# One-hots of every fourth column of the order by destination made on ScalarE, and the columns split anew

**Profiler page.** How to read it: one execution, slowest core, us unless ns; L and a number is a source line. 1 busy time by engine, 2 the same in 40 slices (tenths; PEclk the granted TensorE clock), 3 DMA queues, 4 the chain that set the end, 5 groups by cost and what they waited for, 6 DMA issues and landing times. The chain is left out here.

```text
span 7129.4 us, 103812 instructions
## 1 busy us (share of the span) xinstructions
PE 4887.0 (69%) x24002; PEld 3751.7 (53%) x24003; DVE 4048.9 (57%) x13015; ACT 1357.5 (19%) x4594; POOL 3666.8 (51%) x4192
## 2 busy tenths in 40 slices
PE   5757886967888798749975554754444444668865
PEld 3116775636666677548863433643333333448854
DVE  7866664058999899750125553254444443666532
ACT  0000002133333222222220003220010002331111
POOL 3657773026666577501136776527757771770023
PEclk6876776989999899969987777865555555765587
DMA  0003333336666544115543331012221111110045
GB/s 29 2 19 105 104 105 74 105 101 200 210 211 212 140 128 128 47 35 192 194 147 102 104 105 28 15 36 52 53 41 28 26 26 24 8 8 0 0 153 170
DMA packets 333064, 617.83 MB, mean 87 GB/s; under 512 B 98778, under 2 KB 217499, under 8 KB 322672
## 3 DMA queue, kind: packets, MB, share of 16 engines
q0 software_dynamic: 154032, 314.79, 17.8%
q1 hardware_dynamic: 178620, 301.32, 12.9%
q10 hardware_dynamic: 260, 0.02, 0.0%
HBM read 506.86 MB, written 109.00 MB: 86 GB/s over the span
## 5 line engine op out<-in xcount | busy, mean ns | idle before, releaser
L752 PE MATMUL sum_ps<-sum_rows,sum_oh 128*125 128x256 f32 x1760 | 719.8, 540 | 372.9 <-DMA sum_rows<-z,sum_idx_s 247.3
L752 PEld LDWEIGHTS sum_ps<-sum_rows,sum_oh 128*125 128x125 f32 x1760 | 402.5, 258 | 483.3 <-issue 311.9
L247 POOL DMA_INDIRECT sorted_by_src<-graph_by_src_records,graph_by_src_row x416 | 427.7, 1028 | 296.7 <-issue 125.2
L1210 DVE TENSOR_REDUCE scores_top<-scores_ps 125x8 f32<-125x1024 f32 x440 | 534.6, 1217 | 45.8 <-PE scores_ps L1284 20.9
L616 POOL DMA_INDIRECT sum3a_rows<-z,sum3a_idx_s x440 | 417.1, 948 | 263.4 <-issue 133.2
L1098 POOL DMA_INDIRECT scores_rows<-kv,scores_idx_s x440 | 419.5, 953 | 255.7 <-issue 193.9
L616 POOL DMA_INDIRECT sum3b_rows<-z2t,sum3b_idx_s x440 | 416.1, 946 | 191.0 <-issue 126.5
L616 POOL DMA_INDIRECT sum_rows<-z,sum_idx_s x440 | 417.5, 949 | 157.0 <-issue 127.3
L616 POOL DMA_INDIRECT sum_rows<-y,sum_idx_s x440 | 417.0, 948 | 145.3 <-issue 118.8
L1280 PE MATMUL scores_ps<-scores_far,scores_away 128*125 128x512 bf16 x880 | 349.0, 397 | 144.0 <-DVE scores_top L1210 142.3
L752 PE MATMUL sum3b_ps<-sum3b_rows,sum3b_oh 128*125 128x64 f32 x880 | 211.7, 421 | 330.6 <-DMA sum3b_rows<-z2t,sum3b_idx_s 303.8
(11 more groups left out here) (650 smaller groups left out, 11919.1 us busy)
## 6 DMA issues: line engine op xcount, KB each, us to landing
net1r_w<-in_L_ffn_W SPq DMA_DIRECT2D x64, 1024.0 KB
v_sorted<-scores_rows SPq DMA_DIRECT2D x110, 512.0 KB, 4.8
att_rows<-v_sorted SPq DMA_DIRECT2D x110, 512.0 KB
net_w<-in_L_ffn_W SPq DMA_DIRECT2D x60, 512.0 KB
net_w<-in_L_ffn_w SPq DMA_DIRECT2D x16, 1024.0 KB
out<-net1r_y SPq DMA_DIRECT2D x32, 256.0 KB
out<-net_y SPq DMA_DIRECT2D x28, 256.0 KB
sum_rows<-y,sum_idx_s POOLq DMA_INDIRECT x440, 2.8
```

Source lines behind the costliest of these rows:

```text
L247: pool.indirect_dma_start(table.sorted_d, bass.IndirectOffsetOnAxis(ap=table.row[:, n:n + 1], axis=0), table.records[:, n * FIELDS:(n + 1) ...
L752: ins = nc.tensor.matmul(ps[st.slot % 2][:, u * 256:u * 256 + width], oh[st.slot][:, u * 128:u * 128 + P], rows[st.slot][:, u * width:(u + ...
L1210: V.tensor_reduce(top[st.slot % 2][:, u * heads:(u + 1) * heads], ps[u % 2][:].rearrange("p (h e) -> p h e", e=EC), AX.X, ALU.max).then_in ...
```

**Old kernel.**

| | before |
|---|---|
| time, median of 3 runs (lowest to highest) | 7130.37 us (7130.19 to 7131.95) |
| the profiled execution's own time | 7131.22 us |
| its span | 7129.4 us |
| VectorE busy in 300 to 340 us of the span | 40.00 of 40.00 us |
| TensorE busy in 300 to 340 us | 31.60 us, 117 matmuls |
| GpSimd busy in 300 to 340 us | 31.16 us |
| ScalarE busy in 300 to 340 us | 0.00 us |
| granted TensorE clock, 243 to 250 us | 0.60 of full speed |
| granted TensorE clock, 250 to 432 us | 1.00 |

**Computes.**

```python
def _scatter_add(tgt, idx, src, axis=0):
    return tgt.at[idx].add(src)
...
    x = x + _L0_gnn_ref(_layernorm(x, axis=-1), L0_gnn_W_neigh, L0_gnn_W_self, L0_gnn_b_self, src, dst)
...
    x = x + _L3_ffn_ref(_layernorm(x, axis=-1)[None], ...)[0]
    return x
```

**Change tried.** ORDER_AT goes from 270 to 292: 292 columns go by one-hots and 124 by scatters. Of the 292, every fourth (73) is made by ScalarE, in rings of four buffers of their own, and the other 219 by VectorE as before, in rings of eight. ScalarE makes a one-hot by squaring the distance (chunk minus the column of numbers, and lane minus the column of numbers) and taking the rectifier of 1 minus the square, or, scaled, of the value minus the value times the square; that is five activations a column. VectorE makes two negated copies of the scale factors for it, ahead of its own one-hots. TensorE takes the columns in their order.

```diff
-def permute(nc, kit, name, other_i, places, table, split):
+def permute(nc, c, kit, name, other_i, places, table, split):
...
+    thirds = [n for n in range(split) if n % 4 == 3]
+    turn_of = {n: k for k, n in enumerate(thirds)}
+    rank_of = {n: k for k, n in enumerate(n for n in range(split) if n % 4 != 3)}
...
+        which_a = [s.sb(f"which_a{k}", [128, chunks], F16) for k in range(4)]
+        left_a = [s.sb(f"left_a{k}", [128, 256], F16) for k in range(4)]
+        far_chunk = [s.sb(f"far_chunk{k}", [128, chunks]) for k in range(2)]
+        far_lane = [s.sb(f"far_lane{k}", [128, 128]) for k in range(2)]
+        minus = [s.sb(f"minus{k}", [128, cols]) for k in range(2)]
...
                 for n in range(split):
-                    pe.wait_ge(hot, n + 1)
+                    if n in turn_of:
+                        pe.wait_ge(hot_a, turn_of[n] + 1)
+                        lhs, rhs, sem = left_a[turn_of[n] % 4], which_a[turn_of[n] % 4], used_a
+                    else:
+                        pe.wait_ge(hot, rank_of[n] + 1)
+                        lhs, rhs, sem = left[rank_of[n] % RINGS], which[rank_of[n] % RINGS], used
                     for k in range(2):
...
+            @block.scalar
+            def _(act):
+                act.wait_ge(turned, 2)
+                away_first, away_second = minus
+
+                def measure(k):
+                    at = slice(thirds[k], thirds[k] + 1)
+                    nc.scalar.activation(far_chunk[k % 2][:], kit["chunk"][:, 0:chunks], ACT.Square, bias=places.chunk[:, at],
+                                         scale=-1.0)
+                    nc.scalar.activation(far_lane[k % 2][:], c["iota"][:], ACT.Square, bias=places.lane[:, at], scale=-1.0
+                                         ).then_inc(measured, 1)
+
+                measure(0)
+                for k, n in enumerate(thirds):
+                    at = slice(n, n + 1)
+                    if k > 0:
+                        act.wait_ge(hot_a, k)
+                    if k + 1 < len(thirds):
+                        measure(k + 1)
+                    if k >= 4:
+                        act.wait_ge(used_a, k - 3)
+                    act.wait_ge(measured, k + 1)
+                    nc.scalar.activation(which_a[k % 4][:], far_chunk[k % 2][:], ACT.Relu, bias=c["ones"][:, 0:1], scale=-1.0)
+                    nc.scalar.activation(left_a[k % 4][:, 0:128], far_lane[k % 2][:], ACT.Relu, bias=first[:, at],
+                                         scale=away_first[:, at])
+                    nc.scalar.activation(left_a[k % 4][:, 128:256], far_lane[k % 2][:], ACT.Relu, bias=second[:, at],
+                                         scale=away_second[:, at]).then_inc(hot_a, 1)
...
                 V.tensor_copy(row[:], row_f[:]).then_inc(placed, 1)
+                for to, given in zip(minus, (first, second)):
+                    V.tensor_scalar(to[:, 0:split], given[:, 0:split], -1.0, None, ALU.mult).then_inc(turned, 1)
                 step(V.memset(table.rec[:], 1.0))
                 for n in range(split):
-                    if n >= RINGS:
-                        dve.wait_ge(used, n - RINGS + 1)
+                    if n in turn_of:
+                        continue
+                    r = rank_of[n]
+                    if r >= RINGS:
+                        dve.wait_ge(used, r - RINGS + 1)
...
-                dve.wait_ge(used, split)
+                dve.wait_ge(used, len(rank_of))
+                dve.wait_ge(used_a, len(thirds))
...
-ORDER_AT = 270
+ORDER_AT = 292
```

More of the change, by code:

```diff
@@ L470, in permute @@
         placed, landed, fetched = s.sem("placed"), s.sem("landed"), s.sem("fetched")
+        which_a = [s.sb(f"which_a{k}", [128, chunks], F16) for k in range(4)]
[3 more added lines that the diff above has]
+        minus = [s.sb(f"minus{k}", [128, cols]) for k in range(2)]
+        turned, measured, hot_a, used_a = (s.sem(n) for n in ("turned", "measured", "hot_a", "used_a"))
         sent = [s.sem(f"sent{g}") for g in range(FLIGHTS)]
@@ L502, in _ @@
                 for n in range(split):
-                    pe.wait_ge(hot, n + 1)
-                    for k in range(2):
-                        ins = nc.tensor.matmul(ps[k][:, 0:chunks], left[n % RINGS][:, k * 128:(k + 1) * 128],
-                                               which[n % RINGS][:], start=(n == 0), stop=(n == split - 1))
-                    ins.then_inc(used, 1)
+                    if n in turn_of:
[4 more added lines that the diff above has]
+                        lhs, rhs, sem = left[rank_of[n] % RINGS], which[rank_of[n] % RINGS], used
@@ new lines, in _ @@
+                    for k in range(2):
+                        ins = nc.tensor.matmul(ps[k][:, 0:chunks], lhs[:, k * 128:(k + 1) * 128], rhs[:],
+                                               start=(n == 0), stop=(n == split - 1))
+                    ins.then_inc(sem, 1)
+            @block.scalar
[23 more added lines that the diff above has]
+                                         scale=away_second[:, at]).then_inc(hot_a, 1)
@@ L529, in _ @@
                 V.tensor_copy(row[:], row_f[:]).then_inc(placed, 1)
+                for to, given in zip(minus, (first, second)):
+                    V.tensor_scalar(to[:, 0:split], given[:, 0:split], -1.0, None, ALU.mult).then_inc(turned, 1)
                 step(V.memset(table.rec[:], 1.0))
                 for n in range(split):
-                    if n >= RINGS:
-                        dve.wait_ge(used, n - RINGS + 1)
+                    if n in turn_of:
[3 more added lines that the diff above has]
+                        dve.wait_ge(used, r - RINGS + 1)
                     at = slice(n, n + 1)
-                    V.tensor_scalar(which[n % RINGS][:], kit["chunk_h"][:, 0:chunks], places.chunk[:, at], None, ALU.is_equal)
-                    V.tensor_scalar(left[n % RINGS][:, 0:128], kit["lane_h"][:], places.lane[:, at], first[:, at],
+                    V.tensor_scalar(which[r % RINGS][:], kit["chunk_h"][:, 0:chunks], places.chunk[:, at], None, ALU.is_equal)
+                    V.tensor_scalar(left[r % RINGS][:, 0:128], kit["lane_h"][:], places.lane[:, at], first[:, at],
                                     ALU.is_equal, ALU.mult)
-                    V.tensor_scalar(left[n % RINGS][:, 128:256], kit["lane_h"][:], places.lane[:, at], second[:, at],
+                    V.tensor_scalar(left[r % RINGS][:, 128:256], kit["lane_h"][:], places.lane[:, at], second[:, at],
                                     ALU.is_equal, ALU.mult).then_inc(hot, 1)
-                dve.wait_ge(used, split)
+                dve.wait_ge(used, len(rank_of))
+                dve.wait_ge(used_a, len(thirds))
                 step(V.tensor_copy(part[:], ps[0][:, 0:chunks]))
@@ L2939, in model @@
                            side=[(by_src, SRC_AT[0], SRC_AT[1] - SRC_AT[0])])
-                    permute(nc, kit, "order", src_i, places, by_dst, ORDER_AT)
+                    permute(nc, c, kit, "order", src_i, places, by_dst, ORDER_AT)
                 bucket(nc, c, kit, "by_dst3", dst3_i, src3_i, None, by_dst3, None)
```

**Estimate beforehand.** The prediction took the scatter branch to end the ordering stage, with the one-hot branch staying below it. Scatter issues fall from 200 to 170 us, later stages only shift, so 7130 less 30 gives 7100 us, range 7093 to 7111.

**Effect.** New time over old: 0.9959, so close to no change.

| | before | after |
|---|---|---|
| time, median | 7130.01 us, 6 runs (7125.25 to 7131.95) | 7101.55 us, 6 runs (7094.10 to 7103.71) |
| ratio, with its 95% interval | | 0.9959 [0.9946, 0.9972] |
| profiled execution, its span | 7131.22 us, 7129.4 us | 7101.54 us, 7099.3 us |
| stage that puts the edges in order, barrier to barrier | 222.2 us | 182.5 us |
| attention stage, barrier to barrier | 480.0 us | 487.5 us |

The medians differ by 28.5 us. The times from barrier to barrier are worked out from the starts of the instructions in the two traces; differences are taken before rounding.

What follows compares the result with a forecast made beforehand.

Steps and rivals of the forecast that it cites:

- Its main point: Stage ordering the edges: two branches, scatters end it, so only the scatter branch pays; 22 issues fewer, about 30 us gone.
- The pace of the scatters: Ordering stage, GpSimd: 111 of 124 issues at 1.38 us and 13 at 1.27, 170 us against 200 before.
- The saving of this term: Scatter branch of the ordering stage: 170 us of issues against 200 before, about 30 us gone.
- ScalarE, a size that was off: ScalarE's one-hots in the ordering stage: about 2.2 us a column, 73 columns ending near 403 us.
- the wide activation: ScalarE's 440-wide activation, two in each one-hot column: estimated at 0.5 us each.
- The narrow ones: ScalarE's three narrow activations in each one-hot column: about 0.3 us each.
- two scales from a tile and a drained pipeline: Addition to ScalarE's column: raises 1.9 us for five activations to about 2.2 us.
- break-even: ScalarE's time a column at which the one-hot branch ends level with the scatters: 2.44 us.
- TensorE ended at 413 us and not 402: TensorE in the ordering stage: busy 0.54 us a column, 158 us in all, ending near 402 us.
- VectorE stopped at 408 and not 395: VectorE's one-hots in the ordering stage: 219 columns at 0.69 us, 151 us, so it may stop near 395.
- The next stages only shift: Stages after the ordering stage: they only shift, so the 30 us gained there comes off the kernel's 7130.

**Why the prediction was right, and which of its steps were not.**

The prediction was 7100 us, 30 less than the kernel before, and 7101.55 was measured, 28.5 less. Its main point held: two branches run side by side in the stage that orders the edges, the one-hots (made by VectorE, now by ScalarE too, and multiplied by TensorE) and the scatters (GpSimd), and the later one ends it.

**The cause.** The time comes from 22 columns fewer on the branch that ended the stage, and it can be had only because ScalarE's 73 columns let the other branch take them in time. Each half alone gives little. With the split moved and VectorE alone making 292 columns, the one-hots ended at 447 us, 34 us behind the last scatter's issue, and the stage became 6.8 us shorter. With ScalarE's columns but 146 scatters as before, VectorE idled 43.8 us for the scatters, and the stage became 9.3 us shorter. Both together make it 39.6 us shorter (182.5 in place of 222.2), and the kernel 28.5. Of the 39.6, 37.7 lie between the first issue and the last (161.3 us in place of 199.0): about 30 for 22 issues fewer at 1.37 us, and 7.5 for a quicker pace of those that are left.

**The pace of the scatters, step missed.** The prediction took 1.38 us an issue until VectorE stops and 1.27 after it, 170 us in all for the 124. It was 161 us, 1.31 each, though VectorE was at work for longer than forecast: 1.37 us apart until 300 us, and 1.28 from then on, when VectorE, held back behind ScalarE's columns, began to have gaps. An issue then often takes 0.96 us in place of 1.07, and now and then a VectorE instruction takes 0.54 in place of 0.33. With a ring of 32 buffers in place of eight, which takes the holding back away and leaves ScalarE and TensorE as they are, the pace was 1.38 us again until VectorE stopped, the stage 7.7 us longer, and the kernel 7111.13 us against 7135.70 of the kernel before beside it. This shows that holding VectorE back is the cause; how a gap of VectorE spares the issues behind it is not shown. The saving of this term was sized 9 us too small. The Trainium skill (page "SBUF — State Buffer", section "Who interferes with whom") has GpSimd and a VectorE instruction in a 2-port mode share one pair of ports, which whoever issues first holds for its whole instruction, the other being blocked. That either of the two can be the one that pays agrees with these traces: 39 of the 40 VectorE instructions over 0.40 us started 0.40 to 0.54 us behind the start of an issue. A wait for a whole issue is not seen: the price was 0.1 us in an issue of 1 us, or 0.1 to 0.2 us in one VectorE instruction. Which mode VectorE's instructions ran in, no run here shows.

**ScalarE, a size that was off.** 2.2 us a column were forecast, and an end near 403 us. It took 2.31, and ended at 412. The term that was off is the wide activation: the two of a column started their followers after 0.57 and 0.56 us, not 0.5. The narrow ones took 0.29 against 0.3, and what was added for two scales from a tile and a drained pipeline came to 0.31 us against 0.3. It cost nothing in the stage, as the scatters still ended it, but little was left. The forecast had 403 us against a table read back at 421, so 18 us, and break-even at 2.44 us a column. With the table back at 415.9 and the one-hots summed at 412.9, two VectorE instructions behind them, VectorE waited 1.65 us; by that, break-even was near 2.33 us a column (an estimate: 1.65 us over 73 columns on top of 2.31). ScalarE's pace is also why TensorE ended at 413 us and not 402, as it takes the columns in order; VectorE stopped at 408 and not 395 because its ring of eight filled up behind them, and at 395.7 with the ring of 32.

**"The next stages only shift", step missed.** The attention stage, whose instructions are the same, took 487.5 us in both profiles of the changed kernel and 480.0 and 479.0 in both of the kernel before. GpSimd's 356 scatters last longest in it (the stage ends 10 us behind the last one in either kernel), and in the changed kernel 33 and 34 of them took over 1.12 us, against 2 and none. This gives back 7.5 to 8.5 us. Why they fall into the slower rhythm is not settled: it isn't chance from one execution to the next, neither half of the change alone brought it (479.3 and 480.6 us), both halves together with a ring of 32 brought it too (485.2), and a run meant to shift the scatters in time moved them by 0.03 us only. In one pair of profiles the first 34 scatters start at the same times to 0.03 us, and the slower rhythm begins at the 36th.

So that the total came out within 1.5 us is luck: two steps missed by nearly the same in opposite directions. About 9 us more were gained in the stage than forecast, and about 8 were lost behind it.

**What to carry to other kernels.**

Where two branches of a stage run side by side, a helper engine pays only together with the new split, and the split only as far as the helper carries it: size both ends, here 2.31 us a column on ScalarE against an estimated 2.33 at break-even, with the scatters' pace as measured and not as it was before. Next, letting an engine run ahead can cost time: VectorE without its waits made the stage 7.7 us longer, for the issues of GpSimd, which ended it, slowed from 1.31 to 1.37 us each. And look at the other stages in a second profile of both kernels before a loss there is called noise.

**What the runs showed of the hardware.**

- A scatter's issue on GpSimd took 1.07 us (1.38 from start to start) beside a VectorE that ran 16-bit operations without a gap, and 0.96 (1.26) beside an idle one. With gaps of VectorE both occurred (48 and 76 of 124), and in 40 cases a VectorE instruction was longer instead, up to 0.55 us for 0.33.
- ScalarE's activations of 440 elements took 0.65 to 0.66 us and started their followers after 0.56 to 0.57; of 128 elements 0.39 and 0.29. A scale from a tile added 0.09 us.
- The pace of 356 issues in a stage whose instructions were the same was 1.32 us in one kernel and 1.34 in the other, and repeated in a second profile of each: 7.5 to 8.5 us in a stage of 480. What sets it is open.
